# A MoE, attention and mixture stack on one core: first-batch, attention and end steps reordered, and GpSimd summing its three products of the mixture itself

## The edit

- First MoE batch: the low part of the down weights is made at expert 1 instead of expert 3; the second part of the up weights' low half is split in two; normalising batch 1, its transposes, its router and batch 2's transposes each come one expert later, and the last of them ends in the next batch.
- Attention: the first scores are issued ahead of the last down product of the MoE and the transposes of the last normalised batch; the exponentials come ahead of the copies for those; the keys of the next batch are split one half pair earlier; a copy of the tree's path matrix moves from the end of the first MoE to its second batch.
- Mixture: GpSimd adds its three products with two additions of its own; TensorE adds four results (three pairs and this sum) instead of six.
- End: VectorE instead of GpSimd makes the last two low parts of the last tree; the copy, transposes, addition and store of the last batch go in two halves.

```diff
 
-        SUMS = 6
+        SUMS = 4
...
-            for b in range(NB):
+            for b in range(NB - 1):
                 sp.wait_ge(x_new, base + b + 1)
                 sp.dma_start(out[b].rearrange("(c p) d -> p c d", p=P), X[:, TT * b:TT * (b + 1), :]).then_inc(s_out, 16)
-            sp.wait_ge(s_out, 16 * NB)
+            for half in range(2):
+
+                sp.wait_ge(x_new, base + NB + half)
+                c = slice(TT // 2 * half, TT // 2 * (half + 1))
+                sp.dma_start(out[NB - 1].rearrange("(c p) d -> p c d", p=P)[:, c, :],
+                             X[:, TT * (NB - 1) + c.start:TT * (NB - 1) + c.stop, :]).then_inc(s_out, 16)
+            sp.wait_ge(s_out, 16 * (NB + 1))
...
                     over_batches(p, body)
                     if p == 0:
                         rotated(1)
-                        pool.wait_ge(s_late, 128)
-                        nc.gpsimd.tensor_copy(path[:], path_raw).then_inc(w_ready["path"], 1)
                         rotated_low(1)
                     else:
                         weights_low("tin", 3)
...
                             mixture_rstd(b - 1)
                         gate_product(1)
+
+                        pool.wait_ge(s["prod_p"], 3 * b + 2)
+                        nc.gpsimd.tensor_tensor(prod_p[:, 1, :], prod_p[:, 0, :], prod_p[:, 1, :], ALU.add).then_inc(s["sum_p"], 1)
                         gate_product(2)
+                        pool.wait_ge(s["prod_p"], 3 * b + 3)
+                        pool.wait_ge(s["sum_p"], 2 * b + 1)
+                        nc.gpsimd.tensor_tensor(prod_p[:, 2, :], prod_p[:, 1, :], prod_p[:, 2, :], ALU.add).then_inc(s["sum_p"], 1)
                     over_batches(p, body)
                 else:
                     if ph.startswith("tree"):
...
                                     n = n0 - 1 if final else n0 + b - 1
                                     rstd_of(n)
                                     shift_of(n)
+                                if final and last and t == TREES - 1:
+
+                                    break
                                 for j in (NCH * b + 2 * t, NCH * b + 2 * t + 1):
                                     pool.wait_ge(s["h_hi"], j + 1)
                                     pool.wait_ge(s["outp"], at_least(j - NODES + 1))
...
                     def body(b, last, renorm):
                         first = b == 0
-                        late = int(first and p == A + 1)
-                        r0 = 3 if first and p == 0 else late
+                        late = int(first and p == A + 1 or b == 1 and p == 0)
+                        r0 = 4 if first and p == 0 else late
                         for i in range(NX):
...
...
                             if not last:
                                 if i == r0 + 1:
                                     router_exp(s, b + 1)
-                                if i == 7:
...
                         for pr in range(NPAIR):
                             exp(b, pr, 0)
+                            if first and pr == 0:
+
+                                x_high(n0 - 2, NB - 2, psR)
+                                rot_high(1)
                             if pr == 2 and 1 < b + 1 < NB:
                                 rot_high(b + 1)
                             if pr == 1 and not last:
                                 queries_high(b + 1)
-                            if pr == 3 and not last:
-                                keys_high(b + 1)
                             if last and more and pr == 3:
                                 router_exp(S["moe1"], 0)
                             exp(b, pr, 1)
+                            if pr == 2 and not last:
+                                keys_high(b + 1)
                             if pr in (4, 6) or pr in (0, 2) and not first:
                                 av_copy(4 * b + (pr - 4) // 2)
...
...
                     act.wait_ge(s["prod_p"], 3 * NB - 1)
             if PHASES[n_phases - 1] not in ("attn", "mix"):
                 last = S[PHASES[n_phases - 1]]
-                done, count = (last["down"], NX * NB) if "down" in last else (last["outp"], NCH * NB)
-                y_copy(NB * (n_phases + 1) - 1, done, count)
+                act.wait_ge(last["outp"], NCH * NB)
+                act.wait_ge(y_ps, NB * n_phases - 1)
+                for half in range(2):
+                    c = slice(L // 2 * half, L // 2 * (half + 1))
+                    copy(yT[:, c], bank[:, psO, c], scale=0.5).then_inc(y_sb, 1)
 
 
...
                     def body(b, last, renorm):
                         first = b == 0
                         chain = n0 + b - 2
-                        late = int(first and p == A + 1)
+                        late = int(first and p == A + 1 or b == 1 and p == 0)
                         for i in range(NX):
                             if first and p == 0:
                                 if i == 1:
-                                    normalised(1, 1)
-                                if i == 2:
-                                    up_low(1, UP_C)
-                                if i == 3:
-                                    x_low(1, 1)
                                     dve.wait_ge(w_hi["down"], 1)
                                     hi, lo, src = weight_pieces("down", 0)
                                     V.tensor_tensor(lo, src, hi.bitcast(F32), ALU.subtract).then_inc(w_ready["down"], 1)
+                                if i == 3:
+                                    normalised(1, 1)
+                                    up_low(1, UP_C1)
                                 if i == 4:
+                                    x_low(1, 1)
+                                    up_low(1, UP_C2)
+                                if i == 5:
                                     router_1(s, 1, psR)
                                     dve.wait_ge(s_x[2], 16)
-                                    normalise(2, 2)
-                                if i == 5:
+                                    statistics(2, 2)
+                                if i == 6:
                                     router_2(s, 1, 0)
                                     router_2(s, 1, 1)
-                                if i == 6:
+                                    aggregate(2)
+                                if i == 7:
                                     router_2(s, 1, 2)
                                     router_2(s, 1, 3)
-                                if i == 8:
-                                    x_low(2, 2)
                             elif not last:
                                 if i == late:
                                     router_1(s, b + 1, psR)
...
                             if b > 1 and pr == 0:
                                 aggregate(n0 + b - 2)
                             clip(b, pr, 0)
+                            if first and pr == 0:
+                                x_low(n0 - 2, NB - 2, psR)
                             if pr in (5, 7) or pr in (1, 3) and not first:
                                 heads(4 * b + (pr - 5) // 2, ((pr - 5) // 2) % 4)
-                            if pr == 3 and not last:
-                                keys_low(b + 1)
                             if first:
                                 if pr == 1:
...
...
                             clip(b, pr, 1)
                             if pr == 1 and not last:
                                 queries_low(b + 1)
+                            if pr == 2 and not last:
+                                keys_low(b + 1)
                             if b in (1, 2) and pr == 7:
...
                             if not final and t == 7:
                                 x_low(n, xb)
                     over_batches(p, body)
+                    if final:
+                        for j in (NCH * NB - 2, NCH * NB - 1):
+                            dve.wait_ge(s["h_hi"], j + 1)
+                            dve.wait_ge(s["outp"], j - NODES + 1)
+                            V.tensor_tensor(node_lo[j % NODES], h_s[:, j % 4, :], node_hi[j % NODES].bitcast(F32), ALU.subtract).then_inc(s["h_lo_v"], 1)
...
-                    pe.wait_ge(m["prod_p"], 3 * b + j // 2 + 1)
-                    src = prod_p[:, j // 2, :]
+                if j == SUMS - 1:
+                    pe.wait_ge(m["sum_p"], 2 * b + 2)
+                    src = prod_p[:, 2, :]
                 else:
-                    pe.wait_ge(m["pair_v"], 3 * b + j // 2 + 1)
-                    src = prod_v[:, j // 2, :]
+                    pe.wait_ge(m["pair_v"], 3 * b + j + 1)
+                    src = prod_v[:, j, :]
                 for c in range(TT):
 
                     ins = mm(bank[:, sum_bank(b), c * P:(c + 1) * P], src[:, c * P:(c + 1) * P], ident[:],
                              start=(j == 0 and c == 0), stop=(j == SUMS - 1 and c == TT - 1))
                 ins.then_inc(m["summed"], 1)
+
+            def down_mm(p, j):
```

(104 more changed lines are left out.)

6 lines of the change are left out of this document (2 added, 4 removed).

## The program it belongs to

```python
x = x + 0.5 * moe(layernorm(x))      # 8 experts, top 2 by softmax, plus one shared expert, SwiGLU
x = x + attention(layernorm(x))      # 16 heads, latent q and k/v, RoPE, causal, clipped scores
x = x + 0.5 * moe(layernorm(x))
x = x + 0.5 * trees(x)    # 8 trees of depth 7: silu(logits) * path mask, then W_out
x = x + mixture(x)
x = x + 0.5 * trees(x)

def mixture(x):
    v = x @ value_W.T
    stacked = stack([v] + [roll(v, -s) for s in SHIFTS])     # 9 shifted copies
    gates = sigmoid(x @ gate_W.T)                            # 9 gates
    return layernorm(sum(stacked * gates)) * gamma + beta
```

## Baseline

| | before |
|---|---|
| time, median of 3 runs | 628.23 us (627.34 to 629.2) |
| the profiled execution: time / span | 627.09 us / 625.3 us |
| TensorE matmul / weight load busy | 579.6 us (93%) / 421.3 us (67%) |
| VectorE / ScalarE / GpSimd busy | 461.6 (74%) / 447.0 (71%) / 338.2 us (54%) |
| chain that ended last, by engine | PE 66%, ACT 10%, DVE 10%, issue 7%, DMA 4%, POOL 2% |
| granted TensorE clock, 0 to 25 us / 25 to 50 us | 0.84 / 0.77 of full speed |

### Profiler output for the unedited kernel

One profiled execution on the slowest core, in us unless ns is written; L12 is line 12 of the kernel. 1 busy time (PEld: TensorE's weight loads), 2 busy tenths in 40 slices (PEclk: granted clock), 3 DMA queues, 4 the chain that ended last, 5 costly groups with the idle time before them and its releaser, 6 DMA issues.

```text
span 625.3 us, 9820 instructions
## 1 busy us (share of the span) xinstructions
PE 579.6 (93%) x3076; PEld 421.3 (67%) x3076; DVE 461.6 (74%) x986; ACT 447.0 (71%) x749; POOL 338.2 (54%) x298
## 2 busy tenths in 40 slices
PE   7789999699998989899999799999999889999996
PEld 4677878464543545567878577777788776777774
DVE  5877787667877787598896587777756777877673
ACT  3477675577774877577687588878876658997774
POOL 3344565701101000057776779888864545988886
PEclk8798999959996989999999899999999999999999
DMA  8402403574553650423133000000000000000000
GB/s 263 145 28 107 137 9 127 152 170 110 128 136 66 163 91 2 136 110 137 60 144 136 2 1 1 2 1 1 1 1 2 0 2 2 0 2 17 18 17 18
DMA packets 21315, 41.31 MB, mean 66 GB/s; under 512 B 2880, under 2 KB 7616, under 8 KB 20000
## 3 DMA queue, kind: packets, MB, share of 16 engines
q1 hardware_dynamic: 21264, 40.69, 22.6%
HBM read 33.21 MB, written 7.47 MB: 65 GB/s over the span
## 4 chain that ended last, share of the span: by engine, by line
PE 66%; ACT 10%; DVE 10%; issue 7%; DMA 4%; POOL 2%; SPq 1%; POOLq 0%; DVEq 0%; ACTq 0%
PE bank L1378 9%; PE bank L1380 9%; PE bank L1379 9%; PE bank L1646 5%; PE bank L1496 4%; PE bank L1499 4%; PE bank L1497 4%; PE bank L1373 4%; PE bank L1626 4%; DMA KS<-k_rows 3%; PE bank L1774 2%; PE bank L1535 2%; ACT work L780 2%; PE bank L1538 2%; PE bank L1536 2%
## 5 line engine op out<-in xcount | busy, mean ns | idle before, releaser
L500 POOL TENSOR_TENSOR QS<-work,KS 128x512 fp32r<-128x512 f32 x72 | 94.8, 1318 | 113.5 <-ACT KS L605 113.0
L595 POOL TENSOR_TENSOR QS<-work,KS 128x512 fp32r<-128x512 f32 x88 | 112.6, 1305 | 26.4 <-ACT KS L605 26.3
L605 ACT ACTIVATE KS<-work 128x512 fp32r<-128x512 f32 x160 | 96.1, 629 | 24.3 <-DVE work L1158 24.1
L836 ACT ACTIVATE work<-bank,tb_s 128x512 f32<-128x512 f32 x128 | 81.4, 685 | 32.0 <-PE bank L1380 30.0
L780 ACT ACTIVATE work<-bank 128x1024 f32<-128x1024 f32 x64 | 77.6, 1246 | 23.0 <-PE bank L1646 12.5
L1301 DVE SCALAR_TENSOR_TENSOR work<-bank,limit_s,work 128x512 f32<-128x512 f32 x128 | 89.8, 744 | 2.1 <-PE bank L1774 0.7
L1255 DVE TENSOR_SCALAR dec<-bank,tb_s 128x512 bf16<-128x512 f32 x64 | 48.0, 750 | 38.2 <-PE bank L1380 37.5
L1378 PE MATMUL bank<-xhi,up_hi 128*128 128x512 f32 x144 | 62.1, 431 | 0.9 <-DVE work L1154 0.6
L1378 PE MATMUL bank<-xhi,tin_s 128*128 128x512 f32 x128 | 62.5, 488 | 0.0
L1190 DVE SCALAR_TENSOR_TENSOR work<-work,caps_s 128x256 f32<-128x256 f32 x64 | 45.4, 710 | 22.5 <-ACT work L780 22.1
L460 POOL TENSOR_TENSOR rstd<-veps,mhalf 128x4 f32<-128x4 f32 x24 | 26.2, 1092 | 59.5 <-DVE veps L942 59.5
(11 more groups left out here) (166 smaller groups left out, 1344.5 us busy)
## 6 DMA issues: line engine op xcount, KB each, us to landing
tin_s<-g_rows SPq DMA_DIRECT2D x31, 512.0 KB, 5.6
QS<-q_rows SPq DMA_DIRECT2D x14, 192.0 KB
KS<-k_rows SPq DMA_DIRECT2D x14, 192.0 KB
q_rows<-mix_w SPq DMA_DIRECT2D x8, 256.0 KB, 2.6
k_rows<-mix_w SPq DMA_DIRECT2D x8, 256.0 KB, 2.3
QS<-q_rows SPq DMA_DIRECT2D x18, 96.0 KB
KS<-k_rows SPq DMA_DIRECT2D x18, 96.0 KB
X<-in_x SPq DMA_DIRECT2D x4, 256.0 KB, 5.7
```

Source lines behind the costliest of these rows:

```text
L500: nc.gpsimd.tensor_tensor(node_lo[j % LAG], h_s[:, j % 4, :], node_hi[j % LAG].bitcast(F32), ALU.subtract).then_inc(s["h_lo"], 1)
L595: nc.gpsimd.tensor_tensor(node_lo[j % NODES], h_s[:, j % 4, :], node_hi[j % NODES].bitcast(F32), ALU.subtract).then_inc(s["h_lo"], 1)
L605: return nc.scalar.activation(dst, src, ACT.Copy, **kw)
L836: nc.scalar.activation(act_s[:, j % 4, :], bank[:, j % 4, :], ACT.Silu, bias=tb[:, i:i + 1]).then_inc(s["silu"], 1)
```

## On the chip

Slower: a run takes 1.0% more time than it did.

| | before | changed |
|---|---|---|
| time, median of 12 runs each | 628.36 us | 635.66 us |
| ratio, 95% interval | | 1.0101 (1.0071 to 1.0131) |
| the profiled execution: time / span | 627.09 / 625.3 us | 633.67 / 631.9 us |
| TensorE matmul busy | 579.6 us (93%) | 579.2 us (92%) |
| VectorE / ScalarE / GpSimd busy | 461.6 / 447.0 / 338.2 us | 464.6 / 446.7 / 347.0 us |

What follows compares the result with a forecast made beforehand. TensorE was taken to bound the kernel on average, the change acting where it waits or other engines' chains set the pace; 3 (MoE), 3.5 (attention), 3 (end) and 2 us (mixture) sum to 11.5: 628.2 to 616.7 us, between 609 and 624.5.

Steps and rivals of the forecast that it cites:

- 2 us were to be gained: Mixture: two additions of 0.89 us a batch leave TensorE; only the first batch, without the loop, gains surely, 2 us.
- 9.5 us were to be gained: Everything outside the mixture: 3 us in the first MoE batch, 3.5 us at the attention's start, 3 us at the end.
- a loop over the normalisation, the last pair and the last additions: Mixture: batches follow at 14.70 us through this loop, TensorE busy 13.57 of 15 us; GpSimd's sum must arrive in time.
- The strongest way to end slower: Mixture: GpSimd's two additions of about 1.25 us lengthen every batch, 10 us, earlier stages return only 6: 632 us; slower 0.06.
- the wait for the down weights: First MoE batch: TensorE's 4.0 us wait goes as VectorE makes the low part two experts earlier; 3 us gained.
- the forecast gain of 3.5 us: Attention's start: earlier scores, exponentials and keys fill part of TensorE's 4.9 us and may keep the clock; 3.5 us.
- The end: Last batch: GpSimd's queueing of 1.86 us and subtraction of 1.25 us leave the path, halves overlap; 3 us.

## Looking back

### Why the prediction was wrong

It said 616.7 us, faster with a chance of 0.87; the kernel became 1.0% slower (ratio 1.0101, 1.0071 to 1.0131), about 6.3 us instead of 11.5 us faster. The mixture's part alone cost 4.2 us (ratio 1.0067, 1.0034 to 1.0101) where 2 us were to be gained, and all the rest alone gave 0.9 us (0.9986, 0.9951 to 1.0021) where 9.5 us were to be gained. The two make 1.0053 together; the rest, up to 1.0101, is no more than the three intervals allow.

- **The main cause of the slower kernel is the mixture, where GpSimd adds up its own products.** The prediction saw that the batches follow one another through a loop over the normalisation, the last pair and the last additions, 14.70 us a batch, and took from this that less work for TensorE is worth nothing there but does no harm: "Only the first batch, without this loop, gains surely: 2 us." That is the step that failed. The first batch did gain, 1.00 us, but the batches then came 16.86 us apart, 2.16 us more, and the stretch from the first tree block to the end of the second was 4.93 us longer (159.18 to 164.11 us; 164.20 us with this part of the change alone).
- **Some 1.6 of the 2.16 us are TensorE's clock.** With two additions fewer TensorE reached the next batch's first gate earlier and waited 2.81 instead of 1.37 us there, with another wait of 0.97 us before; then the granted clock was at 0.52 for the gate and the addition behind it, and these with the next gate and addition took 4.79 instead of 3.19 us, on the loop. With two additions of zeros in the place of the ones taken away the same stretch took 3.19 us again and the batches came 15.27 us apart: TensorE did more and the batch was shorter. The Trainium skill, page "TensorE: Matmul & The Clock Gate", section "HAM oscillation — how this bites in real kernels", tells of a loop in which a wait for a transfer drops the clock in every turn; here the wait is for VectorE, and the trace agrees in the drop, with a mean clock of 0.96, 0.93 and 0.89 in the three stretches of 15 us from 475 us on, where the kernel before had 1.00.
- **The other 0.55 us are two engines beside each other.** VectorE's multiplication by gamma, on the loop and with both inputs in SBUF, took 1.24 instead of 0.69 us while GpSimd's first addition ran, and ended 0.55 us behind it. With that addition moved behind GpSimd's third product, gamma took 0.69 us and the batches came 16.32 instead of 16.86 us apart. The Trainium skill, page "SBUF — State Buffer", section "Who interferes with whom", says that a VectorE instruction with two SBUF inputs and a GpSimd instruction that reads SBUF contend, and that the order of issue decides which of them waits; the trace agrees: gamma, issued second, grew from 0.69 to 1.24 us.
- **The strongest way to end slower was named at the right place with the wrong mechanism.** The prediction had GpSimd's additions themselves, 2.5 us a batch, fall on the loop. They did not: the finished sum was there at 489.36 us and was taken at 492.44 us, and delaying it by moving the first addition shortened the batch. Only the first batch, which has no loop, then waited for it, 1.12 us.
- **With both effects taken away the loss goes.** The whole change with GpSimd's first addition moved and three additions of zeros a batch: 14.91 us apart, ratio 1.0017 (0.9985 to 1.0049). A part stays, 1.8 us between the two tree blocks (161.02 against 159.18 us). Of this 1.1 us are the first batch (26.65 against 25.52 us to its normalisation), in which TensorE is busy throughout and three additions of zeros for the two that it lost are one more. One thing stays open: with two instead of three additions of zeros, and the mixture's change alone, four executions had a ratio of 1.0107 (1.0044 to 1.0170), though the one of them that was profiled lost only 1.66 us there. The other three had a lower mean clock, 0.935 to 0.948 against 0.953, but whether they lost it in the mixture or in the attention no trace shows.
- **Of the 9.5 us that the reordered steps were to bring, nothing measurable came.** This is the other half of the miss. In the first MoE batch 3 us were forecast for the wait for the down weights. That wait of 4.0 us did go, but TensorE then waited 2.61 us for batch 1's normalised rows: VectorE normalised them in 2.77 instead of 1.12 us, with two subtractions of GpSimd beside it. The block's last silu came 2.2 us earlier in the two profiles, but this is not shown to be a gain: it starts between 112.81 and 116.23 us in six executions with the old first MoE, and between 113.07 and 114.91 us in four with the new one. At the start of the attention the forecast gain of 3.5 us was a loss. The prediction took the scores to be able to start earlier, but their rows from HBM set their start: it was 10.23 us after the MoE's last silu, and 10.25 us before the change.

```profile
125.52 1.79 PE L1626 MATMUL bank<-QS,KS 36*128 36x512 f32 x8 [1.45 <-issue]
```

In the changed kernel the first scores waited 5.71 us for these rows, ahead of a last down product whose copy stands before the first exponential on ScalarE. That exponential came 13.1 us after the MoE's last silu instead of 11.4. In the runs with the attention's order unchanged it was 11.4 to 11.7 us, and with the down product put back ahead of the scores 11.0 us; that kernel had a ratio of 0.9951 (0.9911 to 0.9992).
- **The end** was mis-sized: from the last silu on it gained 1.15 us instead of 3 (10.48 against 11.63 us; 9.95 us in one of the four kernels with the new end). The queueing on GpSimd, which was to leave the path, was still in the chain (1.76 us, 1.86 before). VectorE did take over the last two low parts, but beside GpSimd's last two: two subtractions on VectorE took 2.37 us where VectorE's additions of the same size in SBUF take 0.69 us each, GpSimd's two 3.06 us. GpSimd's four of the kernel before, then GpSimd's two and VectorE's two of the changed one:

```profile
614.92 5.02 POOL L595 TENSOR_TENSOR QS<-work,KS 128x512 fp32r<-128x512 f32 x4 [0.44 <-ACT KS L605]
```

```profile
622.69 3.06 POOL L612 TENSOR_TENSOR QS<-work,KS 128x512 fp32r<-128x512 f32 x2 [0.45 <-ACT KS L622]
```

```profile
623.93 2.37 DVE L1344 TENSOR_TENSOR QS<-work,KS 128x512 fp32r<-128x512 f32 x2
```

- **The attention's 3.4 us cannot be put down to the change.** From the first to the last exponential the changed kernel's profile has 129.76 us and that of before 126.33. But kernels with the attention of before had 127.92, 128.36, 129.84 and 132.86 us there (and 136.72 us in an execution that took 636.75 us in all), and kernels with the changed one 125.81, 126.28 and, with the down product put back, 128.64 us. The loss that the two profiles show there is within what one execution of the same code differs from another.

### What to carry to other kernels

Where batches follow one another through a loop over several engines, taking work from the engine that waits in that loop can buy nothing and cost time: here its wait grew, its clock fell, and the half clock was paid on the loop. Before moving work to another engine, look up what runs beside it at that moment, and keep it away from the instructions of the loop that read from the same memory; and before an instruction is put ahead of others in an engine's order, ask when its data land and which engine waits for those behind it. Two profiles of one execution each can show a difference of 3 us in a stretch whose code is the same; a stretch is judged by several executions or by a spacing that repeats.

### What the runs showed of the hardware

- A TensorE kept busy with additions of zeros ran its useful work faster: with 1.78 us of such work a batch added, the batch took 15.27 instead of 16.86 us. It did not hold the clock in every batch: the waits of 1.93 us left it at 1.00, and after the wait of 1.94 us in the last batch it fell.
- The attention, in its old form or in its new one, took between 125.81 and 132.86 us from execution to execution (136.72 us in the one of 636.75 us), with a granted clock that fell at different places: between 225 and 253 us its mean was 0.94 in the execution with 126.33 us and 0.76 in that with 132.86 us, both of the old form. In the two profiles shown it was 0.63 and 0.55 between 125 and 150 us.
- VectorE's subtraction and GpSimd's, side by side in SBUF, took 1.18 and 1.53 us each (2.37 and 3.06 us for two), against 0.69 us for VectorE's additions in SBUF (X plus ck_x) and 1.25 us for GpSimd's subtractions alone.
